# Cross-attention on one Trainium2 core: token scores of heads from two row tiles of 64, with Q and K moved to rows 0 and 64 by on-chip transfers

## The diff under test

The masked copies of K go: K's chunks are evacuated once, as they are. Transfers from SBUF to SBUF then move those heads' 40 rows of Q and K that lie elsewhere to rows 0 or 64, eight transfers for each pair on the queue of SyncE, placed between the loads and stores that were there. The token scores become one matmul for each head, over 40 rows, with heads 0, 3, 6, 2 from row 0 into one bank and heads 1, 4, 7, 5 from row 64 into the other, in turns. TensorE waits for the transfers ahead of the scores. Heads keep this new order through the probabilities; V's columns are picked by it and the rows of Wout put into it on the host. The 32 zero columns beside Wk, and the last chunk's 32 extra rows of K, go.

```diff
--- before.py
+++ after.py
@@ -34,6 +34,9 @@
 QW = HID + HT
 Q_CHUNKS = [slice(0, KC), slice(KC, QC), slice(QC, QW)]
 KL = QW - QC
+HALF = 64
+TAIL_ROWS = HID - QC
+HEAD_ORDER = [0, 3, 6, 2, 1, 4, 7, 5]
 
 M_PART = [0, 0, 0, 1, 1, 2]
 CA_PART = [0, 1, 2, 0, 1, 0]
@@ -151,7 +154,7 @@
 
 
         wq = sb("wq", [XP, XC, QW])
-        wk = sb("wk", [XP, CP, QW])
+        wk = sb("wk", [XP, CP, HID])
         wv = sb("wv", [XP, CP, HID])
         wk_ca = sb("wk_ca", [CAD // 2, 2, PAD])
         wv_ca = sb("wv_ca", [CAD // 2, 2, PAD])
@@ -160,7 +163,7 @@
         wca_t = sb("wca_t", [XP, XC, T])
 
         wq_r = sb("wq_r", [XP, 2 * XC - 1, QW], F32R)
-        wk_r = sb("wk_r", [XP, 2 * CP - 1, QW], F32R)
+        wk_r = sb("wk_r", [XP, 2 * CP - 1, HID], F32R)
         wv_r = sb("wv_r", [XP, 2 * CP - 1, HID], F32R)
         wout_r = sb("wout_r", [XP, 2 * XC - 1, HID], F32R)
 
@@ -196,8 +199,11 @@
         ctxT_r = [sb(f"ctxT_r{i}", [XP, CP, 2 * S], F32R) for i in range(2)]
         qT = sb("qT", [KC, 2, NC, 2 * S])
 
-        k_blocks = sb("k_blocks", [KC, 2, 3, 2, KEYS])
-        k_last = sb("k_last", [KL, 2, 2, 2, KEYS])
+        q_moved = sb("q_moved", [HALF + D, 2, 4, 2 * S])
+        k_rows = sb("k_rows", [KC, 2, 2, KEYS])
+        k_tail = sb("k_tail", [TAIL_ROWS, 2, 2, KEYS])
+        k_moved = sb("k_moved", [HALF + D, 3, 2, KEYS])
+        k_tail_moved = sb("k_tail_moved", [HALF + D, 2, 2, KEYS])
         v_sb = sb("v_sb", [S, 2, 2, HID])
         m = sb("m", [S, 2 * HT])
         m_rest = sb("m_rest", [S, 2 * HT])
@@ -247,6 +253,9 @@
         loaded_xh = sem("loaded_xh")
         loaded_ctx = sem("loaded_ctx")
 
+        q_in_place = sem("q_in_place")
+        k_in_place = sem("k_in_place")
+        k_tail_in_place = sem("k_tail_in_place")
         out_free = [sem("out_free0"), sem("out_free1")]
         zeroed = sem("zeroed")
         made = sem("made")
@@ -347,7 +356,7 @@
             sp.dma_start(caQ[:, :], ca_picked).then_inc(loaded_ca, 16)
             load_ctx(0)
             sp.dma_start(caT[:], ca_cols).then_inc(loaded_caT, 16)
-            sp.dma_start(wk[:, :, 0:HID], Wk).then_inc(loaded_wk, 16)
+            sp.dma_start(wk[:], Wk).then_inc(loaded_wk, 16)
             sp.dma_start(wv[:], Wv).then_inc(loaded_wv, 16)
             load_xh(0)
             for w2, w2_sb in ((Wk_ca, wk_ca), (Wv_ca, wv_ca)):
@@ -367,9 +376,43 @@
 
                 return value if isinstance(value, int) else sp.snap(value)
 
+            def move_k_tail(filled, par):
+                sp.wait_ge(d_drained, filled)
+                sp.dma_start(k_tail_moved[HALF:HALF + D, par], k_tail[D:2 * D, par]) \
+                    .then_inc(k_tail_in_place, 16)
+
+            def move_k(filled):
+                sp.wait_ge(d_drained, filled)
+                sp.dma_start(k_moved[HALF:HALF + D, 0:2], k_rows[D:2 * D]).then_inc(k_in_place, 16)
+                sp.dma_start(k_moved[0:D, 0], k_rows[2 * D:KC, 0]).then_inc(k_in_place, 16)
+                sp.dma_start(k_moved[HALF:HALF + D, 2], k_rows[2 * D:KC, 1]).then_inc(k_in_place, 16)
+
+            def move_q_tail(filled, par):
+                sp.wait_ge(a_drained, filled)
+                sp.dma_start(q_moved[HALF:HALF + D, par, 2], qT[D:2 * D, par, 2]) \
+                    .then_inc(q_in_place, 16)
+
+            def move_q(filled, par):
+                sp.wait_ge(a_drained, filled)
+                sp.dma_start(q_moved[HALF:HALF + D, par, 0:2], qT[D:2 * D, par, 0:2]) \
+                    .then_inc(q_in_place, 16)
+                sp.dma_start(q_moved[0:D, par, 0], qT[2 * D:KC, par, 0]).then_inc(q_in_place, 16)
+                sp.dma_start(q_moved[HALF:HALF + D, par, 3], qT[2 * D:KC, par, 1]) \
+                    .then_inc(q_in_place, 16)
+
+            move_q_tail(RING_A.no("prologue", "QM")[0] + 1, 0)
+            move_q(RING_A.no("prologue", "QT01")[0] + 1, 0)
+            move_k_tail(RING_D.no("prologue", "KT2")[0] + 1, 0)
+            move_k(RING_D.no("prologue", "KT01")[0] + 1)
+
             def body(at):
                 more, ahead = at.kind != "last", at.a != 0 or at.b + 2 < PAIRS
-                first = at.kind == "first"
+                first, par = at.kind == "first", 1 - at.par
+                if more:
+                    tail_out = fixed(RING_D.no(at, "KT2")[0] + 1)
+                    keys_out = fixed(RING_D.no(at, "KT01")[0] + 1)
+                    q_tail_out = fixed(RING_A.no(at, "QM")[0] + 1)
+                    q_out = fixed(RING_A.no(at, "QT01")[0] + 1)
                 if not first:
                     before = [fixed(at.lin(2, b - 2)) for b in range(2)]
                     out_made = [fixed(RING_D.no(at, f"out{b}")[0] + 1) for b in range(2)]
@@ -382,18 +425,28 @@
                     xg_made = fixed(RING_A.no(at, "XG")[0] + 1)
                 if not first:
 
-                    for b in range(2):
-                        sp.wait_ge(d_drained, out_made[b])
-                        store(b, before[b])
+                    sp.wait_ge(d_drained, out_made[0])
+                    store(0, before[0])
+                if more:
+                    move_k_tail(tail_out, par)
+                if not first:
+                    sp.wait_ge(d_drained, out_made[1])
+                    store(1, before[1])
                     if more:
-                        load_x(row, 1 - at.par)
+                        load_x(row, par)
                 if more and ahead:
                     sp.wait_ge(x_split, x_done)
                     load_xT(pair)
                     sp.wait_ge(ctx_split, ctx_done)
                     load_ctx(pair)
+                if more:
+                    move_q_tail(q_tail_out, par)
+                    move_k(keys_out)
+                if more and ahead:
                     sp.wait_ge(a_filled, xg_made)
                     load_xh(pair)
+                if more:
+                    move_q(q_out, par)
 
 
             body(At(0, 0, 0, "first"))
@@ -431,7 +484,6 @@
             pool.wait_ge(made, 4)
             gp.memset(m_stack[:, :, 0:4, MAX_COL:MAX_COL + 3], 1.0).then_inc(made, 1)
             gp.memset(m_stack[:, :, 4:8, MAX_COL + 3:MAX_COL + 6], 1.0).then_inc(made, 1)
-            gp.memset(wk[:, :, HID:QW], 0.0).then_inc(zeroed, 1)
             gp.memset(zeros[:], 0.0).then_inc(zeroed, 1)
             gp.memset(xg[:, :, :, HD:HD + 1], 1.0)
             gp.memset(xg[:, :, :, HD + 1:], 0.0).then_inc(made, 1)
@@ -541,7 +593,6 @@
             def high_weight(w, parts, full):
                 copy(parts[:, 0:full + 1], w[:]).then_inc(w_high, 1)
 
-            act.wait_ge(zeroed, 1)
             act.wait_ge(loaded_wk, 16)
             high_weight(wk, wk_r, CP - 1)
             def setup(name):
@@ -794,19 +845,10 @@
                 par = 0 if at == "prologue" else 1 - at.par
                 src = piece(at, name)
                 if name == "KT01":
-                    for j in range(3):
-                        for c in range(2):
-                            ins = v.tensor_scalar(
-                                k_blocks[:, c, j],
-                                src[0:KC, c * 2 * KEYS:(c + 1) * 2 * KEYS]
-                                    .rearrange("p (b k) -> p b k", b=2),
-                                hmask[:, 0, j, 0:1], None, ALU.mult)
+                    ins = copy(k_rows[:].rearrange("p c b k -> p (c b k)"), src[0:KC, 0:4 * KEYS])
                 elif name == "KT2":
-                    for j in range(2):
-                        ins = v.tensor_scalar(
-                            k_last[:, par, j],
-                            src[0:KL, 0:2 * KEYS].rearrange("p (b k) -> p b k", b=2),
-                            hmask[0:KL, 0, j, 0:1], None, ALU.mult)
+                    ins = copy(k_tail[:, par].rearrange("p b k -> p (b k)"),
+                               src[0:TAIL_ROWS, 0:2 * KEYS])
                 else:
                     ins = copy(m_rows[:, :, :, :],
                                src[:, 0:2 * S].bitcast(BF16)
@@ -1170,9 +1212,9 @@
                     if name == "KT2":
                         pe.wait_ge(ctx_split, split(CTX_SPLIT))
                     for i, k in enumerate((0, 1) if name == "KT01" else (2,)):
-                        rows = KL if k == 2 else KC
+                        rows = TAIL_ROWS if k == 2 else KC
                         last = passes(dst[0:rows, i * 2 * KEYS:(i + 1) * 2 * KEYS], C_PASSES,
-                                      lambda w, half, c: wk_r[:, w, Q_CHUNKS[k]],
+                                      lambda w, half, c: wk_r[:, w, KC * k:KC * k + rows],
                                       lambda w, half, c: ctxT_r[half][:, c, :]
                                       .rearrange("p (b k) -> p b k", b=2)[:, :, 0:KEYS])
                 elif name in ("V0", "V1"):
@@ -1218,16 +1260,19 @@
             def token_scores(at, b):
 
                 tok = slice(b * S, (b + 1) * S)
-                for half, runs in enumerate((((0, 0, 3), (1, 0, 1)), ((1, 1, 2), (2, 0, 2)))):
```

(33 more changed lines are left out.)

## The program it belongs to

```python
query = hidden_states @ Wq                 # x: (16, 128, 320)
keyt = enc @ Wk                            # enc: ctx[:, :124], 192 features
valt = enc @ Wv
hs = _mha(query, keyt, valt)               # 8 heads, scores / sqrt(40), softmax, weighted sum
ca_q1 = jnp.einsum('btc,th->bch', ca, Wq_ca)      # ca: ctx[:, 124:]
ca_q1 = ca_q1[:, indices, :]
ca_hs1 = _mha(ca_q1, residual, residual)
ca_hs2 = _mha(ca_hs1 @ Wq, ca @ Wk_ca, ca @ Wv_ca)
out = (hs + ca_hs2) @ Wout + b_out + residual
```

## The kernel as it stood

| | |
|---|---|
| median of three executions | 267.62 us (266.4 to 270.07) |
| profiled execution | 265.44 us, span 263.6 us, mean granted TensorE clock 0.954 of full speed |
| TensorE matmul (PE) busy | 222.4 us, 84% of the span |
| TensorE weight load (PEld) busy | 195.8 us, 74% |
| VectorE (DVE) busy | 197.3 us, 75% |
| ScalarE (ACT) busy | 116.9 us, 44% |
| GpSimd (POOL) busy | 53.8 us, 20% |
| chain that ended last | DVE 37%, PE 32%, issue 10%, ACT 10%, DMA 4%, SPq 4% |
| of it `k_blocks` L799 on DVE | 4% |
| of it token scores L1226 on PE | 3% |
| store of one sequence, 160 KB | 1.8 us from issue to landing (median of 16) |

### Its profile

The page is one execution under the profiler, slowest core; times in us unless marked ns, Lnnn a source line. Parts: engine busy times, 40 slices in busy tenths (PEclk is TensorE's granted clock), DMA queues, the critical chain, the costliest instruction groups (busy, mean ns, idle before and its releaser), DMA issues.

```text
span 263.6 us, 5751 instructions
## 1 busy us (share of the span) xinstructions
PE 222.4 (84%) x1788; PEld 195.8 (74%) x1802; DVE 197.3 (75%) x548; ACT 116.9 (44%) x422; POOL 53.8 (20%) x138
## 2 busy tenths in 40 slices
PE   0279689999379998999799979997999799989784
PEld 0269566989278986799588968896879677976683
DVE  2875957888554987699686988698869785988583
ACT  3235626162406454627342754374447345525551
POOL 3330170205000350033202340134003500300000
PEclk9999968999959997999799999999999889999999
DMA  7993221029902500152005100510051003000101
GB/s 235 246 263 121 56 64 39 2 68 208 179 2 85 175 0 2 51 153 57 0 25 174 56 0 25 174 56 0 25 174 56 0 0 99 0 0 2 50 0 52
DMA packets 12181, 19.61 MB, mean 74 GB/s; under 512 B 1462, under 2 KB 8470, under 8 KB 12166
## 3 DMA queue, kind: packets, MB, share of 16 engines
q1 hardware_dynamic: 11343, 18.30, 25.2%
q10 hardware_dynamic: 823, 1.11, 1.5%
HBM read 14.17 MB, written 2.62 MB: 64 GB/s over the span
## 4 chain that ended last, share of the span: by engine, by line
DVE 37%; PE 32%; issue 10%; ACT 10%; DMA 4%; SPq 4%; another core or an unknown queue 1%; DVEq 1%; ACTq 0%; POOL 0%
DVE neg_max L819 7%; ACT probs L627 7%; DVE k_blocks L799 4%; PE bank_d L1071 4%; SPq L404 4%; PE scores L1226 3%; DVE ca_less L706 3%; PE bank_a L1076 3%; DVE scores L882 3%; PE bank_d L1122 2%; PE scores L1071 2%; DMA wca_t<-in_Wq_ca 2%; DMA vw_stack<-vw_part 2%; PE bank_d L1076 2%; PE bank_d L1322 2%
## 5 line engine op out<-in xcount | busy, mean ns | idle before, releaser
L627 ACT ACTIVATE probs<-scores,neg_max 128x124 f32<-128x124 f32 x128 | 44.5, 377 | 12.8 <-DVE neg_max L819 12.8
L819 DVE TENSOR_REDUCE neg_max<-scores 128x4 f32<-128x512 f32 (+1 forms) x64 | 40.7, 675 | 4.4 <-PE scores L1198 2.7
L1076 PE MATMUL bank_a<-xT_r,wq_r 128*120 128x256 f32 (+1 forms) x192 | 28.7, 302 | 11.4 <-DVE xT_r L734 11.4
L616 ACT ACTIVATE probsT<-turned 128x512 f32<-128x512 f32 x32 | 17.4, 594 | 46.3 <-remote 39.2
L1076 PEld LDWEIGHTS bank_a<-xT_r,wq_r 128*120 128x120 f32 (+1 forms) x192 | 25.4, 193 | 12.9 <-issue 12.7
L1269 PE MATMUL bank_d<-v_sb,probsT 124*128 124x40 f32 x256 | 31.3, 278 | 0.0
L1269 PEld LDWEIGHTS bank_d<-v_sb,probsT 124*128 124x128 f32 x256 | 30.7, 192 | 0.0
L627 ACT ACTIVATION_READ_ACCUMULATOR probs<-scores,neg_max 128x1 f32 x128 | 28.3, 221 | 0.0
L1226 PE MATMUL scores<-k_blocks,qT 120*128 120x372 f32 (+2 forms) x96 | 24.2, 389 | 0.0
L1322 PE MATMUL bank_d<-wout_r,hsT_r 128*128 128x320 f32 x128 | 24.2, 330 | 0.0
L451 POOL TENSOR_TENSOR m_parts<-m,zeros 128x64 bf16<-128x64 f32 x7 | 2.2, 321 | 104.1 <-ACT m L523 104.1
(11 more groups left out here) (134 smaller groups left out, 417.5 us busy)
## 6 DMA issues: line engine op xcount, KB each, us to landing
xT<-in_x_cols SPq DMA_DIRECT2D x8, 384.0 KB, 3.9
x_h<-in_x_heads SPq DMA_DIRECT2D x8, 360.0 KB, 3.6
x_sb<-in_x SPq DMA_DIRECT2D x8, 320.0 KB, 3.3
vw_stack<-vw_part SPq DMA_DIRECT2D x16, 160.0 KB, 4.7
out<-out_sb SPq DMA_DIRECT2D x16, 160.0 KB, 1.8
ctxT<-in_ctx_cols SPq DMA_DIRECT2D x8, 256.0 KB, 3.9
wqT<-in_WqT ACTq DMA_DIRECT2D x1, 506.2 KB, 7.4
wq<-in_Wq ACTq DMA_DIRECT2D x1, 480.0 KB, 4.8
```

The source lines that it names most:

```text
L616: nc.scalar.activation(probsT[:, 4 * half:4 * half + 4, :], turned[half].rearrange("k (h q) -> k h q", h=4), ACT.Exp) \
L627: last = nc.scalar.activation(probs[:, h, 0:keys], scores[half][:, k * keys:(k + 1) * keys], ACT.Exp, bias=neg_max[:, h:h + 1], accum_out= ...
L819: v.tensor_reduce(neg_max[:, 4 * half:4 * half + 4], scores[half][:, 0:4 * keys].rearrange("q (h k) -> q h k", h=4), AX.X, ALU.max, negate ...
L1076: ins = mm(dst, stationary(w, half, c), moving(w, half, c), start=first and i == 0, stop=last and i == len(steps) - 1)
```

## Forecast, written ahead of the run

TensorE and VectorE were taken to bound the steady part together. 0.4 + 0.7 = 1.1 us for each of eight pairs, 9 us, plus 1 us in the prologue, gave 257.5 us, range 249 to 267 us.

## Timing with the edit

The kernel now needs 2.4% more time.

The kernel got slower: 274.16 us (273.37 to 276.11, four executions) against 268.85 us for the kernel before beside it, a ratio of 1.0239 (95% interval 1.0128 to 1.0351): slower for certain, though not for certain by more than 2%. The profiled execution took 274.38 us, its span is 272.5 us against 263.6 us, and TensorE's mean granted clock is 0.899 of full speed against 0.954.

What follows compares the result with a forecast made beforehand.

Steps and rivals of the forecast that it cites:

- VectorE's part: VectorE's evacuation of K per pair: 1.7 us less at the large part, mostly not counting, and about 0.4 us at the tail.
- the large evacuation of K: On VectorE, six masked evacuations per pair (2.4 us) become one 120x496 copy near 0.68 us: 1.7 us less, mostly without effect.
- the tail: VectorE's two evacuations right ahead of the maxima ScalarE awaits, 0.85 us, become one: about 0.4 us less per pair, counted.
- The scores: Token scores on TensorE: 2.0 us per sequence become 1.2 to 1.3 us, gaining 0.7 us; only the second sequence's counts.
- the strongest way to slower: Row tiles run one behind the other, 16 records take 3 us: 2 us more per pair, 284 us; slower by over 2%: 0.09.
- the sum of 0.4 + 0.7 = 1.1 us: Gain for each of eight pairs: 0.4 us from VectorE's tail evacuation plus 0.7 us from the second sequence's scores; 9 us.
- the 1 us: In the prologue, a gain of 1 us on top of the 9 us from the eight pairs.
- The transfers cost nothing: SBUF transfers of Q and K: no cost, as Q is evacuated at 176.2, used at 188, and transfers take 2 to 4 us.

## Looking back

### Why the prediction was wrong

Forecast were 257.5 us, 4% faster; measured were 274.16 us against 268.85 us, 2.4% slower (ratio 1.0239, interval 1.0128 to 1.0351). The main cause is that the small gain of each pair was outweighed by two losses outside what the forecast had added up: sixteen old transfers now stood in a queue behind the new ones (3.5 us), and TensorE's granted clock was at half for 55 us of the traced span instead of 24 us. With the sixteen transfers put ahead again and TensorE's gaps filled with matmuls without use, the changed kernel took 263.92 us, 0.9823 of before (0.975 to 0.9896). The same matmuls brought the kernel before to 265.52 us, so with both treated alike the change gains 1.6 us (3.3 us with seven more such matmuls in its last pair), and not the 10 us that were forecast.

**VectorE's part held.** The forecast gave VectorE 1.7 us less at the large evacuation of K, of no effect since VectorE next waits for TensorE, and 0.4 us less at the tail (K's last chunk, of two heads), of effect. One copy of 120x496 took 0.67 us where six masked ones had taken 2.4 us, and the 0.41 us that VectorE then waits for the weighed heads were new. The tail's copy took 0.41 us instead of 0.85 us.

**The scores were faster than forecast, the gain of a pair smaller.** Forecast were 1.2 to 1.3 us for a sequence; the two row tiles ran side by side and took 1.15 us instead of 1.9 us. The Trainium skill, page "TensorEngine Tiling (Array Packing)", section "Key Properties", says that tiles load weights and multiply independently and in parallel; the trace agrees, with two records at each start. So the strongest way to slower that the forecast named, tiles one behind the other, did not occur. But the sum of 0.4 + 0.7 = 1.1 us for each pair was mis-sized. At full clock, with the same matmuls without use in both kernels' gaps, five pairs took 26.17 us on the mean in the changed kernel and 26.85 us in the kernel before: 0.7 us. Some 0.2 us of the tail's 0.4 us went with the filling of both banks in turns: from the turned channel scores to ScalarE's first exponential a pair takes 2.43 us before (187.85 to 190.28 us), 2.20 us after (165.63 to 167.83 us), and 2.03 us with the old shapes of the scores and everything else changed. What took the other 0.2 us of the pair's 1.1 us no run shows. Nor is the 1 us seen that the forecast gave to the prologue: TensorE's wait of 2.42 us there ends at 33.68 us before and at 34.48 us after, and in the other traces of either kernel at 32.91 to 35.51 us.

**"The transfers cost nothing" failed, by their place and not by their landing.** The forecast looked at whether Q and K arrive in time. They do: in the trace TensorE never waited for them. It did not look at what else stands in SyncE's queue. In the first pair the sixteen transfers that stack `vw_stack`, on the path to the second pair's output, came behind three moves that wait for Q's last evacuation: their first was issued at 63.25 us instead of 57.50 us, about 1.8 us of that because the first pair itself ran later (it started 0.8 us later, and its first stretch of half clock lasted 10.2 us instead of 6.8 us). TensorE waited 7.9 us for the last of the sixteen instead of 4.7 us. With the sixteen put ahead of the moves they started at 59.34 us, TensorE waited 5.1 us, and the kernel took 270.62 us, 3.5 us less, with all eight moves for each pair still in it.

**The clock was taken as given, and that was the larger error.** The forecast read all its terms from a trace with a mean clock of 0.954 and applied them to a kernel that ran at 0.899. That is no chance of two traces: four executions of the changed kernel ran at 0.899 to 0.905, nineteen of the kernel before at 0.930 to 0.953. In the traces five of six pairs had a stretch of half clock where three had one, at about 1.1 us each, and the last stage ran at half clock for 17.1 us, which made it 25.5 us instead of 20.05 us. Four runs show that this is the clock's doing and not work that was added. With matmuls without use in TensorE's gaps no such fall is left in the steady pairs of either kernel. With ten such matmuls in the last pair's gap alone the kernel got 2.2 us faster (271.93 us). With seven more behind the last pair's scores the last stage went from 23.65 to 20.9 us and the kernel from 263.92 to 262.25 us, 0.9743 of before (0.9674 to 0.9813).

**What stays open is why the changed kernel falls to half clock so often.** Row tiles are not needed for it: with the sixteen transfers ahead, the scores in their old shapes and all else changed, three executions took 270.6 to 272.0 us at a clock of 0.911, and the trace of one of them has the same falls. But row tiles may add to it. Six other executions of that kernel took 265.8 to 269.1 us at 0.929 to 0.941, though it spends more time on the scores; with row tiles, three of four took 270.3 to 271.1 us at 0.910 and one 266.06 us at 0.922. Nor does a longer gap explain it. The gap ahead of the turned channel scores leaves TensorE busy for 1.46 us of 3 us in both kernels. Windows of the changed kernel (busy time of each engine, then granted clock, DMA share and GB/s), in which the clock falls behind it:

```profile
157.00:160.00 3.00, 1.46 (x12) 1.17 (x13) 2.30 (x7) 0.46 (x1) 1.40 (x3) 0.91 0.00 0
160.00:163.00 3.00, 3.00 (x30) 2.25 (x28) 2.18 (x6) 1.62 (x5) 0.28 (x1) 0.52 0.00 0
```

And windows of the kernel before, in which it stays at full:

```profile
180.00:183.00 3.00, 1.46 (x15) 1.23 (x16) 2.27 (x8) 0.34 (x2) 1.40 (x2) 1.00 0.00 0
183.00:186.00 3.00, 2.75 (x36) 2.09 (x34) 2.55 (x9) 2.37 (x6) 0.32 (x1) 1.00 0.00 0
```

The Trainium skill, page "TensorE: Matmul & The Clock Gate", section "Part 1: The HAM clock gate", says of the window in which TensorE's activity is watched that it is "free-running — it doesn't reset when your kernel starts". That fits a gap of one length with two outcomes and a kernel with two groups of times; that it is the cause here no run shows. The traces hold a hint. In the changed kernel the falls of the steady pairs begin at 104.87, 132.18, 159.49, 186.79 and 214.10 us, 27.3 us after one another, and behind the first of these pairs one with a fall takes 27.0 to 27.2 us, so the next fall comes at nearly the same place of the next pair, just behind its gap. In the kernel before such a pair takes 27.9 us and one without 26.7 us, and the falls begin at 99.67, 126.97 and 208.89 us. That the changed kernel's pairs keep step with the falls would explain five against three, but it is argued, not shown. A shift of the pairs against the clock's falls, for instance by a delay of some tenths of a microsecond in each pair, was not tried.

### What to carry to other kernels

Before a transfer is put into a queue, read everything that stands behind it there, the setup of the first iterations too: a new entry's wait becomes the wait of all later ones, even if nobody waits for the new one. Where TensorE's gaps are near to costing it its clock, a gain of a few tenths of a microsecond for each iteration can be undone by one more fall of about 1.1 us; read the granted clock by stages of both kernels before the busy times are compared, and fill the gaps of both with the same work without use to measure a change at equal clock. A faster unit behind which an equally busy one stands gives a new wait (here 0.41 us), not time.

### What the runs showed of the hardware that was not expected

Work without use made kernels faster: with matmuls that nobody reads in its gaps the kernel before went from 269.18 to 265.52 us, 0.9842 (0.9753 to 0.9932); in the trace the clock no longer fell in its last five pairs, which accounts for 1.8 us of it. One issue of a move took 0.71 to 0.76 us on SyncE's queue whatever its size (medians, 38.8 to 80 KB), so eight for a pair hold the queue for some 5.8 us of 27. The granted clock also fell, for 10.2 us, when TensorE had been busy for 4.29 of the 4.40 us before (the run with ten matmuls in the last pair's gap): to be busy then did not keep it.
